# Two graph layers on one core: reordered steps between them, one late tile summed ahead of the last block, linears over three banks, a padding pair left out

**Profile.** How to read it: one execution, slowest core, us unless ns; L and a number is a source line. 1 busy time by engine, 2 the same in 40 slices (tenths; PEclk the granted TensorE clock), 3 DMA queues, 4 the chain that set the end, 5 groups by cost and what they waited for, 6 DMA issues and landing times.

```text
span 2178.4 us, 45894 instructions
## 1 busy us (share of the span) xinstructions
PE 1912.3 (88%) x11139; PEld 1168.5 (54%) x11139; DVE 1335.5 (61%) x4417; ACT 505.5 (23%) x1333; POOL 1539.6 (71%) x1649
## 2 busy tenths in 40 slices
PE   8889889889989888988867989989989899889987
PEld 5345445445445444544564556656556566556555
DVE  4666666666666666666735555656555655555655
ACT  5211211211211212121252222222222222222222
POOL 1777777777777777777307777777777777777775
PEclk9989989988998999999888898999898989898988
DMA  5333333333333333333212222222222222222223
GB/s 167 91 95 90 96 90 96 90 94 90 87 91 94 91 95 91 95 91 90 70 54 66 71 69 72 70 71 70 71 70 70 71 69 71 70 71 70 70 71 83
DMA packets 141054, 179.46 MB, mean 82 GB/s; under 512 B 59893, under 2 KB 98965, under 8 KB 140698
## 3 DMA queue, kind: packets, MB, share of 16 engines
q0 software_dynamic: 77568, 132.49, 24.8%
q1 hardware_dynamic: 63098, 42.47, 7.3%
q10 hardware_dynamic: 288, 3.21, 0.4%
HBM read 171.77 MB, written 6.14 MB: 82 GB/s over the span
## 4 chain that ended last, share of the span: by engine, by line
PE 26%; issue 21%; DMA 17%; DVE 15%; POOL 15%; DVEq 3%; SPq 1%; ACT 1%; POOLq 0%; ACTq 0%
POOL rows L514 15%; DMA rows<-h_rows,idx 14%; DVE prod L834 7%; PE ps L596 4%; PE ps L590 4%; PE ps L605 3%; DMA edge_in<-in_edge 3%; DVE prod L830 3%; PE ps L586 3%; PE ps L572 3%; PE ps L574 2%; DVEq L843 2%; PE ps L741 1%; PE ps L731 1%; PE ps L727 1%
## 5 line engine op out<-in xcount | busy, mean ns | idle before, releaser
L514 POOL DMA_INDIRECT rows<-h_rows,idx x1616 | 1533.4, 949 | 622.4 <-issue 415.9
L830 DVE TENSOR_TENSOR prod<-ps,rows 128x256 f32<-128x256 f32 x808 | 339.5, 420 | 407.8 <-DMA rows<-h_rows,idx 194.5
L834 DVE TENSOR_TENSOR prod<-ps,rows 128x288 f32<-128x288 f32 (+1 forms) x1616 | 574.3, 396 | 0.0
L528 ACT ACTIVATE hidden<-ps 128x128 f32<-128x128 f32 (+1 forms) x808 | 244.8, 329 | 1408.9 <-PE ps L572 535.2
L605 PE MATMUL ps<-sel,part 128*128 128x96 f32 (+2 forms) x2828 | 406.3, 275 | 69.5 <-DVE acc L847 46.9
L605 PEld LDWEIGHTS ps<-sel,part 128*128 128x128 f32 (+2 forms) x2828 | 352.5, 183 | 186.2 <-DVE acc L847 67.4
L590 PE MATMUL ps<-weights,hidden 128*128 128x192 f32 x1616 | 413.5, 384 | 32.8 <-DVE prod L834 29.6
L596 PE MATMUL ps<-prod,whot 128*32 128x416 f32 (+1 forms) x3232 | 377.6, 543 | 1.1 <-issue 1.1
L590 PEld LDWEIGHTS ps<-weights,hidden 128*128 128x128 f32 x1616 | 284.7, 210 | 172.2 <-ACT hidden L528 86.9
L847 DVE TENSOR_TENSOR acc<-acc,ps 128x256 f32 (+1 forms) x404 | 155.5, 385 | 266.2 <-issue 225.1
L586 PE MATMUL ps<-weights,hidden 64*128 64x224 f32 x1616 | 279.3, 423 | 15.3 <-DVE prod L834 14.3
(11 more groups left out here) (135 smaller groups left out, 883.5 us busy)
## 6 DMA issues: line engine op xcount, KB each, us to landing
edge_in<-in_edge SPq DMA_DIRECT2D x101, 256.0 KB
rows<-h_rows,idx POOLq DMA_INDIRECT x1616
edge_in<-in_edge SPq DMA_DIRECT2D x202, 20.0 KB
h_rows<-h_out SPq DMA_DIRECT2D x10, 400.0 KB, 3.0
idx<-in_src SPq DMA_DIRECT2D x202, 4.0 KB
x_rows<-in_x_rows SPq DMA_DIRECT2D x5, 400.0 KB, 4.0
attr<-in_attr ACTq DMA_DIRECT2D x1, 1616.0 KB, 10.3
out<-acc SPq DMA_DIRECT2D x4, 400.0 KB, 4.3
```

What stands on the lines that cost most here:

```text
L514: pool.indirect_dma_start(out=rows[:, q, h], out_offset=None, in_=h_dram[l], in_offset=bass.IndirectOffsetOnAxis(ap=idx[:, par, 2 * q + h: ...
L528: act.activation(hidden[:, q * wide:(q + 1) * wide], hid_ps[:, q * wide:(q + 1) * wide], ACT.Silu, scale=scale).then_inc(e.hidden, 1)
L830: dve.tensor_tensor(prod[:, q, :, 0:2 * S].rearrange("p h (k c) -> p h k c", k=2), w[:, :, 0:2 * S].rearrange("p h (k c) -> p h k c", k=2) ...
L834: ins_ = dve.tensor_tensor(prod[:, q, h, 2 * S:layer.pn].rearrange("p (k i c) -> p k i c", k=layer.k, i=3), spread(w[:, h, 2 * S:layer.wn] ...
```

**Timings so far.**

| | before |
|---|---|
| median of three runs | 2186.46 us |
| profiled execution, its time | 2180.19 us |
| its span | 2178.4 us |
| PE busy | 1912.3 us (88%) |
| POOL busy | 1539.6 us (71%) |
| DVE busy | 1335.5 us (61%) |
| ACT busy | 505.5 us (23%) |
| gathers, POOL L514 | x1616, 1533.4 us, mean 949 ns |
| mean granted TensorE clock | 0.903 |

**Computes.**

```python
def layer0(x):
    h_s, h_v = s @ lin1_ws * a, einsum('nci,cd->ndi', v, lin1_wv) * a
    w = silu(edge_attr_64 @ fc_w1) @ fc_w2
    es, ev = h_s[src], h_v[src]
    mid = products(w, es, ev, edge_attr_4)
    agg = segment_sum(mid, dst) / sqrt(16)
    pre = self_connection(x) + linear2(agg) * a
    return concat([silu(pre_s[:, :64]), sigmoid(pre_s[:, 64:96])[:, :, None] * pre_v])

def layer1(x):
    x1 = linear(x, a) + linear(x, a_crystal)
    w = silu(edge_attr_10 @ W_fc1) @ W_fc2
    agg = segment_sum(products(w, x1[src], edge_attr_4), dst) / sqrt(16)
    return sin(pi / 8) * self_connection(x) + cos(pi / 8) * linear3(linear2(agg))

x = layernorm(x + layer0(x))
x = layernorm(x + layer1(x))
```

**Patch.**

- The last group of padding edges is no longer gathered, multiplied or waited for, in either layer.
- TensorE sums late tile 23 after the sums of the last block and before that block is placed. In the stretch between the layers it sums tile 24 after the linears of step 0.
- VectorE's step is split in three parts (`gated`, `summed`, `normed`), and the gate and sum of step j+1 are issued around the norm of step j. ScalarE copies the turned rows in two halves, takes the next deviation before it collects the linears, and clears afterwards.
- The linears of steps 0 to 3 use banks 7, 0 and 1 alone. In the last step VectorE and ScalarE share the copies, rows to be stored first.
- At the end, `normal` is split; VectorE takes tile 23's rows ahead of the scalings.

```diff
     early = len(node_at)
+    ahead = int(early < n_rows and 2 * ITER // 4 * (n_pairs - 1) >= -(-(early + 1) * P * n_edges // n_nodes) + ITER)
+    last_q = min(Q, max(1, -(-(n_edges - (n_iter - 1) * ITER) // GROUP)))
+    n_prod = n_iter * Q - Q + last_q
+
+    def groups(i):
+        return range(last_q if isinstance(i, int) and i == n_iter - 1 else Q)
...
             def body(i, par):
                 hold(pool, e.index[par], 8 * i + 16 - 8 * par)
-                for q in range(Q):
+                for q in groups(i):
                     hold(pool, e.prod, i * Q + q - Q + 1)
                     for h in range(2):
                         pool.indirect_dma_start(
...
+
+        def products_of(b):
+            return min(2 * b + 2, n_prod) if isinstance(b, int) else 2 * b + 2
...
             def block_sums(b, slot):
 
                 pe.wait_ge(e.whot, b + 1)
-                pe.wait_ge(e.prod, 2 * b + 2)
+                pe.wait_ge(e.prod, products_of(b))
                 wait(pe, e.part, b - 1)
                 tile_sums(slot, e.zsum)
...
                 begun = not isinstance(i, int) or i > 0
                 for slot in range(2):
                     b = 2 * i + slot
-                    radial(i, 2 * slot)
+                    if 2 * slot in groups(i):
+                        radial(i, 2 * slot)
...
-                    radial(i, 2 * slot + 1)
+                    if 2 * slot + 1 in groups(i):
+                        radial(i, 2 * slot + 1)
...
@@ -671,48 +686,59 @@
                 body(n_iter - 1, last=True)
                 block_placed(n_pairs - 2, 0)
                 block_sums(n_pairs - 1, 1)
+                left = early + ahead
+                if ahead:
+                    pe.wait_ge(e.added, n_pairs - 1)
+                    if l == 1:
+                        wait(pe, n2_read, early)
+                    node_sums(pe, l, early, late_sums(l, early))
                 block_placed(n_pairs - 1, 1)
                 pe.wait_ge(e.added, n_pairs)
-                left = early
             if l == 1:
                 for t in range(left, n_rows):
-                    wait(pe, n2_read, t if t == left else t - 1)
-                    node_sums(pe, 1, t, bank[6 + t % 2][:, 0:2 * D])
+                    wait(pe, n2_read, t - ahead if t == left else t - 1)
+                    node_sums(pe, 1, t, late_sums(1, t))
                 return
-            first_steps = clear if not general else 0
-            for t in range(left, n_rows):
-                wait(pe, n1_scaled, t if t == left else t - 1)
-                node_sums(pe, 0, t, late_pre(t))
-                if t == left and first_steps:
-                    turn(pe, 0)
-            pe.wait_ge(n1_scaled, n_rows)
             for j in range(n_steps):
-                if j or not first_steps:
-                    turn(pe, j)
+                if j == 1 or general or clear < 3:
+                    for t in range(left, n_rows):
+                        wait(pe, n1_scaled, t)
+                        node_sums(pe, 0, t, late_sums(0, t))
+                    left = n_rows
+                turn(pe, j)
                 linears(pe, j)
...
         def turn(pe, j):
             pe.wait_ge(n1_x1, j + 1)
-            wait(pe, n1_copied, 2 * j)
+            wait(pe, n1_copied, 4 * j)
...
+        def lin_banks(j):
+            return (7, 0, 1, 2, 7) if j == n_steps - 1 else (7, 0, 1, 7, 0)
+
         def linears(pe, j):
 
-            pe.wait_ge(n1_copied, 2 * j + 2)
+            final = j == n_steps - 1
+            used = {0: NB * j - NB + 4, 1: NB * j, 2: NB * j - NB + 3, 3: NB * j + 1, 4: NB * j + 2}
+            if final:
+                used[3], used[4] = 0, NB * j + 1
+                pe.wait_ge(n1_scaled, n_rows)
             for t in range(NB):
-                wait(pe, n1_lin_used, j * NB + 1 if t == NB - 1 else j * NB - NB + t + 1 if t else j * NB)
-                o = bank[LIN_BANKS[t]][:, 0:2 * D].rearrange("p (m c) -> p m c", m=2)
+                if t in (0, 2):
+                    pe.wait_ge(n1_copied, 4 * j + t + 2)
+                wait(pe, n1_lin_used, used[t])
+                o = bank[lin_banks(j)[t]][:, 0:2 * D].rearrange("p (m c) -> p m c", m=2)
...
-        def late_pre(t):
-            return bank[(7, 2)[t % 2]][:, 0:192]
+        def late_sums(l, t):
+            return bank[2][:, 0:192] if l == 0 else bank[6 + t % 2][:, 0:2 * D]
...
                 spread(gates[j][:, :, S:96], 2, 3), ALU.mult))
+
+        def summed(dve, j, step):
+
+            y = x1[j]
...
+
+        def normed(dve, j, step):
+
+            y = x1[j]
             dve.wait_ge(n1_std, j + 1)
...
             else:
-                with_nodes(dve, n_iter, body)
+                with_nodes(dve, n_iter - 1, body)
+                body(n_iter - 1)
                 for w in range(n_pairs - 2, n_pairs):
                     add(w)
                 left = early
-                if l == 1:
-                    normal(dve, 0)
             if l == 1:
                 for t in range(left, n_rows):
-                    node_rows(dve, 1, t, bank[6 + t % 2][:, 0:2 * D], link)
+                    if not general and t == early:
+                        deviation2(dve, 0)
+                    node_rows(dve, 1, t, late_sums(1, t), link)
+                    if not general and t == early:
+                        scalings2(dve)
...
                 if general:
-                    normal(dve, 0)
-                normal(dve, 1)
+                    deviation2(dve, 0)
+                    scalings2(dve)
+                deviation2(dve, 1)
                 return
             step = Link(dve, n1_chain, 0)
             dve.wait_ge(comp_placed, 16 * len(comp_parts))
-            gated_steps = 0
-            for t in range(left, n_rows):
-                if not general and gated_steps < min(2, clear):
-                    gated(dve, gated_steps, step)
-                    gated_steps += 1
-                node_rows(dve, 0, t, late_pre(t), link)
-            for j in range(gated_steps, n_steps):
-                gated(dve, j, step)
+            late = list(range(left, n_rows))
+
+            def scale_late(k):
+                while late and k:
+                    t = late.pop(0)
+                    node_rows(dve, 0, t, late_sums(0, t), link)
+                    k -= 1
+
+            if general or clear < 3:
+                scale_late(n_rows)
+            gated(dve, 0, step)
+            summed(dve, 0, step)
+            for j in range(n_steps):
+                if j + 2 == clear:
+                    scale_late(n_rows)
+                if j + 1 < n_steps:
+                    gated(dve, j + 1, step)
+                normed(dve, j, step)
+                if j == 0:
+                    scale_late(ahead)
+                if j + 1 < n_steps:
+                    summed(dve, j + 1, step)
+            j = n_steps - 1
+            wait(dve, n1_stored[j % 2], 16 * (j // 2))
+            for t in (1, 3):
+                dve.wait_ge(n1_lin, NB * j + t + 1)
+                ins_ = dve.tensor_copy(h_out[:, j % 2, t], bank[lin_banks(j)[t]][:, 0:D])
+            ins_.then_inc(n1_last_dve, 1)
+            for t in (1, 3):
+                ins_ = dve.tensor_copy(base[NB * j + t], bank[lin_banks(j)[t]][:, D:2 * D])
+            ins_.then_inc(n1_base_dve, 1)
...
+        def scalings2(dve):
+
+            for t in by_dve:
+                dve.tensor_scalar(result[t], result[t], stat2[:, t, 0:1], std2[:, 1, t:t + 1], ALU.subtract,
+                                  ALU.mult).then_inc(n2_out_dve, 1)
...
-                hold(sp, n1_lin_used, NB * j + NB)
+                if j < n_steps - 1:
+                    hold(sp, n1_lin_used, NB * j + NB)
+                else:
+                    hold(sp, n1_lin_used, NB * j + 1)
+                    hold(sp, n1_last_act, 1)
+                    hold(sp, n1_last_dve, 1)
                 sp.dma_start(step_rows(h_dram[1])[j], h_out[:, j % 2]).then_inc(n1_stored[j % 2], 16)
             edge_loads(sp, 1, 1)
...
                 act.wait_ge(n1_var, j + 1)
                 act.activation(std[:, 0], stat[:, :, 1], ACT.Sqrt, bias=eps[:]).then_inc(n1_std, 1)
 
+            def clear_step(j):
+
                 cols = min(n_pad * U1 - j * NB * U0 * P, NB * U0 * P)
...
             def turned_to_sbuf(j):
                 act.wait_ge(n1_turned, j + 1)
                 wait(act, n1_lin, NB * j)
-                act.activation(ts, turned[:, :, 0], ACT.Copy).then_inc(n1_copied, 1)
-                act.activation(tv, turned[0:96, :, 1:3], ACT.Copy).then_inc(n1_copied, 1)
+                for r in (slice(0, 2), slice(2, NB)):
+                    act.activation(ts[:, r], turned[:, r, 0], ACT.Copy).then_inc(n1_copied, 1)
+                    act.activation(tv[:, r], turned[0:96, r, 1:3], ACT.Copy).then_inc(n1_copied, 1)
 
             def collect(j):
                 wait(act, n1_stored[j % 2], 16 * (j // 2))
-                for t in range(NB):
+                if j < n_steps - 1:
```

(77 more changed lines are left out.)

**Effect.** New time over old: 0.9979, so close to no change.

The kernel after the change takes 2183.47 us (median of 22 runs, 2179.65 to 2188.86), the kernel before 2188.18 us (22 runs, 2184.28 to 2194.3): ratio 0.9979, 95% interval 0.9971 to 0.9988, so 2.6 to 6.3 us faster, 4.6 at the middle. A second comparison, on another chip (12 against 29 runs), gives 0.9994 (0.9981 to 1.0008). A ratio compares all runs of two kernels and not their medians, which can lie further apart: 2180.14 and 2183.57 us in the second comparison. Gains in us are worked out from the ratios.

A forecast was written before the change was run, and what follows sets the result against it. The edge loops, about 1,000 us each and held by the gathers, were taken to stay unchanged, so only three short stretches could gain. The sum was 2186.5 - 1 - 1.5 - 1 = 2183 us, range 2176 to 2188.

The forecast's parts named there:

- the padding group: Last group of each layer: two gathers of 949 ns go, a chain keeps part; last sums about 1 us earlier per layer.
- The reordered steps: Between the layers: repaired waits shrink the stretch, late tile in front included, by about 1 to 2 us net of padding.
- The late tile in front of the last placing: Between the layers: tile 23, 5.4 us on TensorE, delays everything behind it by 3 to 5 us.
- The second step's price: Between the layers: some 13 us expected for the second step, against 8 to 9 us for later ones.
- The end: After layer 1's loop: tile 24 starts about 2 us earlier, scalings and stores follow later; counted as 1 us gained.
- The failure named for the other side: Tile 23 costs 5.4 us in both stretches, ScalarE's gates hold steps: about 2191 us; chance of over 0.2% slower 0.14.

**Why the prediction was right in its time and half wrong in its sum.**

The one part of the change that gains time by itself is the padding group that is no longer gathered, and it is the best supported cause of the measured gain. With that group alone left out of the kernel before (and the last two iterations of the loops written out, which the reordered steps have too), the time fell by 4.8 us (ratio 0.9978, interval 0.9964 to 0.9992) and in a second timing by 5.2 us (0.9976, 0.9967 to 0.9985). A luckier clock explains little of this: the mean granted clock of these runs was 0.890 and 0.893, that of the kernel before beside them 0.890 and 0.891, and over the runs of the change 0.01 of it goes with some 5 us. The reordered steps alone gained nothing (1.0007, 0.9992 to 1.0022), and with the late tile ahead but the padding kept the kernel was within its interval of before (0.9992, 0.9973 to 1.001).

That the padding makes the gain inside the change as well is not shown. With the steps reordered and tile 23 left behind the last block, the kernel took 2185.33 us with the padding and 2185.46 us without it, on one chip; each ratio is known to over 3 us to either side, so a gain there is neither seen nor ruled out.

The change as a whole gains 4.6 us in one comparison and 1.3 us, not clear of zero, in another; the prediction of 2183 us, 3.5 us below the three runs of the kernel before that it started from, lies between. That the measured 2183.47 us came within half a microsecond of it is luck in part, as the kernel before took 2188.18 us in the same comparison and not 2186.5, and as errors in the terms cancelled. In the traces the execution is cut at gathers that both kernels have; the 806th is the last of a layer that does not fetch padding.

- **The padding group, predicted at 1 us in each layer since a chain of sums, placing and adding keeps the rest.** By the timings this is the step that failed most: the term was mis-sized, 2 us against 4.8 and 5.2 measured alone. The sum made it smaller still: it takes off 1 us for two layers that the text prices at 1 us each, and with both it gives 2182 us. The reading of the chain was right as far as the traces go: from the 806th gather to the last add of layer 0 it took 12.7 us before (mean of three traces) and 11.4 with the padding out (two), in layer 1 10.9 and 9.9, together 2.2 us. Of these, 1.1 us were left at the events that count, layer 1's first gather (89.3 us after the 806th before, 89.1 after) and the end (24.6 and 23.7). Where the other 3 us and more are is open. The loops of layer 0 spread from 1010.0 to 1022.9 us over the traces; less what their long stops between gathers add (the last section has them), they took 1009.8 us before and 1009.4 with the padding out, so the steady part of that loop does not hold them.
- **The late tile in front of the last placing, predicted to delay everything behind it by 3 to 5 us.** Right: the last add of layer 0 moved from 11.6 us after the 806th gather (three traces with padding out) to 15.7 (three). The stretch from that add to layer 1's first gather fell in turn from 75.8 us (two traces of the reordered steps without the tile) to 71.4 (four with it), since only one late tile is then left in step 1. A cost of 4.0 and a return of 4.4: it is a wash there.
- **The reordered steps, predicted to shrink the stretch by 1 to 2 us net, with some 13 us for the second step and 8 to 9 for later ones.** Half right. From step 1 on the linears start 11.8, 7.8 and 7.8 us apart, as forecast or better in the last two. The second step's price was wrong: steps 0 and 1 lie 21.8 us apart (18.7 and 21.2 in two more traces), as VectorE waits 14.07 us for tile 24's sums. So the linears of steps 0 to 4 start over 47.9 us before and 47.7 after (three traces each, one of the latter with the end's scalings put back): the reordering moved that wait and did not shorten it. What got shorter lies ahead of it, 17.5 us before and 13.3 after from the last add to step 0's linears, and pays for the tile in front. From the 806th gather to layer 1's first the traces show 89.3 us before (87.7 to 90.5, three) and 87.2 after (85.0 to 89.1, three), 2.1 us less; the spreads overlap, and so does the granted clock in this stretch, 0.69 to 0.80 before and 0.76 to 0.78 after.
- **The end, predicted 1 us shorter besides the padding's part.** Wrong in sign. The arithmetic does end earlier: tile 24's sums start 14.6 us after layer 1's 806th gather before and 12.8 after, as forecast, and the last two scalings 20.9 us after it before and 19.6 after (first traces). But the eight scalings of the early tiles now wait for the last add and for tile 23's rows, so the five large stores go out right ahead of the two late ones: the execution ended 2.6 us behind its last arithmetic before, 6.1 and 5.8 us after. From the 806th gather the end took 24.6 us before (three traces) and 26.0 after (two). With the scalings alone put back in front of tile 23's rows, the end took 24.7 us and the kernel 2176.71 us, against 2183.57 for the kernel before and 2180.14 for the change on the same chip. The medians say 3.4 us, the traces 1.2. The prediction saw that the stores would queue later and still counted a gain: it priced the instructions and not the queue.

The failure named for the other side, the tile costing its full sums of 5.4 us in both stretches, did not come: it cost 4.0 us in layer 0, and in layer 1 the last add moved back by 2.2 us (10.0 to 12.2, the change's two traces), and what follows it is 3.5 us shorter than without the tile (17.3 to 13.8). The too small padding term and the end of the wrong sign cancelled in the sum.

The trace times of the two stretches add up to 0.7 us of gain for the change (2.1 less 1.4), less than either timing of it at the middle. For the padding alone, too, the stretches show less than the timing. A part of the gain thus stays unlocated, in loops whose bodies are the same.

On the stores, the Trainium skill ("DMA: Bandwidth & Descriptors", section "Issuing engines are not separate DMA queues") says that DMAs end up on the same 16 engines and interleave, whoever issues them. The traces show the sharing for one issuer, SyncE: the two 80 KB stores landed in 1.9 us at the median before, with the seven issues spread over 9.80 us, and in 3.8 us after, with the seven within 6.64 us.

**What to carry to other kernels.**

Padded work at the end of a stream that sets the pace is the first thing to take out: here it gained about 5 us by itself, and the rebuilt steps by themselves nothing. When work is moved ahead of a last result, ask what its output queue does next, as a store that has to follow five large ones ends the kernel later than the arithmetic says. And where runs scatter by more than the effect, cut the traces at events that both kernels have, and take more than one trace of each before a difference is believed.

**What had not been expected of the hardware.**

The edge loops of the same code differ by up to 13 us from trace to trace. In the first trace after, three windows of the loop of layer 0 (columns: window, us, busy us of PE, PEld, DVE, ACT and POOL, granted clock, DMA share, GB/s) and the rows around a stop of the gathers:

```profile
710.00:730.00 20.00, 18.42 (x136) 9.24 (x128) 14.81 (x47) 5.49 (x17) 14.48 (x16) 1.00 0.36 90
730.00:742.00 12.00, 9.76 (x44) 4.75 (x46) 7.21 (x23) 1.68 (x6) 9.00 (x10) 0.63 0.35 86
742.00:750.00 8.00, 8.00 (x38) 6.80 (x30) 2.50 (x8) 0.52 (x1) 6.17 (x7) 0.50 0.37 101
```

```profile
746.32 1.94 PE L757 MATMUL ps<-weights,acc 128*128 128x192 f32 x6
...
750.56 0.42 DVE L780 TENSOR_SCALAR acc<-ps,coef 128x192 f32<-128x192 f32 x1 [4.73 <-PE ps L618]
...
754.08 0.95 POOL L524 DMA_INDIRECT rows<-h_rows,idx  x1 [2.83 <-DVE prod L868]
```

The granted clock is full (2.4 GHz) in the first window and half (1.2 GHz) in the last, in which a node tile is summed; VectorE then waits 4.73 us and GpSimd's gathers stop for 2.83 us. The clock fell within the window between them, after TensorE had been busy for 18.42 of 20 us. In the eleven traces layer 0 has 34 gaps of over 2.4 us from one gather to the next instead of 1.25, one to six in a trace, and all of them lie at a node tile: 16 take 3.6 to 4.1 us, each with the clock at half in the 8 us ahead of it, the other 18 take 2.4 to 3.0 us with it at 0.87 or above. These stops make most of the spread: with what each takes beyond 1.25 us taken off, the eleven loops lie between 1007.9 and 1011.5 us instead of 1010.0 and 1022.9. TensorE is busy for 88% of the span and the gathers set the pace, and yet the time of a run goes with the clock: over the 22 runs of the change, a mean granted clock 0.01 higher goes with a time about 5 us shorter (a line fitted to them, with much scatter around it). On this the Trainium skill ("TensorE: Matmul & The Clock Gate", Part 1) says that the clock has two states, set by how busy TensorE has been. The two levels agree with the trace; the page puts the half one down to an idle engine, and here it came in the midst of a busy loop.
